# One semaphore per embedding gather, and a wait for two of them ahead of each transpose

## What was changed

Each of the 26 gathers of a tile gets a semaphore of its own, where a group of 6 or 8 shared one. TensorE no longer waits once per group for all of the group's gathers; ahead of each transpose it waits for the two gathers whose columns it reads, after the waits for the PSUM bank.

```diff
-        gathered = [sem(f"gathered{g}") for g in range(NG)]
+        gathered = [sem(f"gathered{f}") for f in range(CATE)]
...
                             in_offset=bass.IndirectOffsetOnAxis(
                                 ap=idx[:, par, field_at(f):field_at(f) + 1], axis=0),
-                        ).then_inc(gathered[g], 16)
+                        ).then_inc(gathered[f], 16)
...
             def transpose_group(x, g, first=False):
                 a, b = GROUPS[g]
-                n = 16 * 2 * (b - a)
-                pe.wait_ge(gathered[g], n * x + n)
                 if g >= 2:
                     pe.wait_ge(ts_lo, NG * x + g - 1)
                 elif not first:
                     all_taken(x - 1)
                 for kt in range(a, b):
+                    for f in (2 * kt, 2 * kt + 1):
+                        pe.wait_ge(gathered[f], 16 * x + 16)
                     last = nc.tensor.transpose(t_bank(g)[:, (kt - a) * P:(kt - a + 1) * P],
                                                xb[:, kt * P:(kt + 1) * P], ident[:, :])
                 last.then_inc(trans_ready, 1)
```

## What the kernel has to compute

```python
cont_emb = emb_table[:13][None, :, :] * conts[:, :, None]
cate_emb = emb_table[cates]                      # (2048, 26, 64)
cc = jnp.concatenate([cont_emb, cate_emb], axis=1)
gram = jnp.einsum('bfd,bgd->bfg', cc, cc)
pairs = gram[:, ROWS, COLS]                      # 741 pairs
X = jnp.concatenate([cont_emb.reshape(B, -1), cate_emb.reshape(B, -1), pairs], axis=1)
X = relu(layernorm(X @ W1 + b1, ln1_g, ln1_b))
X = relu(layernorm(X @ W2 + b2, ln2_g, ln2_b))
return sigmoid(X @ Wout + bout)
```

## Where the time went without the edit

| | |
|---|---|
| median of 3 runs | 834.81 us (834.26 to 836.5) |
| profiled execution | 835.49 us, its span 833.7 us |
| TensorE matmul busy | 773.8 us (93%) |
| VectorE / ScalarE / GpSimd busy | 479.6 / 500.7 / 508.7 us |
| GpSimd's 416 gathers (L459) | 429.4 us busy, mean 1032 ns |
| chain that ended last | PE 83%, POOL 7%, issue 6% |
| mean granted TensorE clock | 0.971 of full speed |

### Its profile

How to read it: one execution, slowest core, us unless ns; L and a number is a source line. 1 busy time by engine, 2 the same in 40 slices (tenths; PEclk the granted TensorE clock), 3 DMA queues, 4 the chain that set the end, 5 groups by cost and what they waited for, 6 DMA issues and landing times.

```text
span 833.7 us, 11403 instructions
## 1 busy us (share of the span) xinstructions
PE 773.8 (93%) x3775; PEld 636.0 (76%) x3775; DVE 479.6 (58%) x954; ACT 500.7 (60%) x831; POOL 508.7 (61%) x456
## 2 busy tenths in 40 slices
PE   6458779999999999999999999999999999999994
PEld 1346568888888888887888878888777888888883
DVE  2446355546565465654656546565466666655666
ACT  0565735765857658576585765857667554445441
POOL 5776167777777777777777777777400243344433
PEclk9779987999999999999999999999999999999998
DMA  9999328576585665748658476674864210111000
GB/s 266 166 147 73 58 45 50 51 27 49 28 48 51 25 48 26 49 49 26 48 26 48 50 25 47 27 49 50 93 203 152 76 51 26 50 50 50 25 1 0
DMA packets 28285, 50.64 MB, mean 61 GB/s; under 512 B 12477, under 2 KB 12733, under 8 KB 28263
## 3 DMA queue, kind: packets, MB, share of 16 engines
q0 software_dynamic: 15536, 15.33, 41.2%
q1 hardware_dynamic: 9991, 26.32, 10.2%
q10 hardware_dynamic: 2736, 8.71, 2.6%
HBM read 41.93 MB, written 8.40 MB: 60 GB/s over the span
## 4 chain that ended last, share of the span: by engine, by line
PE 83%; POOL 7%; issue 6%; DVE 2%; DMA 1%; ACT 1%; POOLq 0%; DVEq 0%
PE acc L496 23%; PE acc L497 22%; PE acc L498 22%; POOL xb L459 6%; PE tr L538 4%; PE gr L575 3%; PE tr L575 3%; PE tr L521 2%; PE gr L521 1%; DMA raw_lo<-in_L_rec_W,rows_sb 1%; PE tr L673 1%; PE gr L673 1%; POOL raw_lo L445 1%; PE tr L547 1%; PE gr L554 1%
## 5 line engine op out<-in xcount | busy, mean ns | idle before, releaser
L459 POOL DMA_INDIRECT xb<-in_L_rec_emb_table,idx x416 | 429.4, 1032 | 134.2 <-issue 129.4
L496 PE MATMUL acc<-w_hi,x_hl 128*128 128x512 f32 x416 | 174.9, 420 | 26.8 <-DVE w_lo L1001 19.3
L497 PE MATMUL acc<-w_lo,x_hl 128*128 128x512 f32 x416 | 165.9, 399 | 0.0
L498 PE MATMUL acc<-w_hi,x_hl 128*128 128x512 f32 x416 | 165.7, 398 | 0.0
L479 POOL TENSOR_TENSOR raw_lo<-raw_lo,raw_hi 128x1024 f32<-128x1024 f32 x15 | 35.9, 2391 | 155.0 <-ACT raw_lo L896 155.0
L745 ACT CAST g_move<-x_hl 64x384 fp32r<-64x384 f32 (+1 forms) x192 | 125.7, 654 | 2.2
L496 PEld LDWEIGHTS acc<-w_hi,x_hl 128*128 128x128 f32 x416 | 80.3, 193 | 48.2 <-DVE w_lo L1001 20.7
L496 PE MATMUL acc<-w_hi 128*128 128x512 f32 x256 | 101.0, 395 | 1.4 <-DVE raw_lo L1187 1.4
L742 ACT CAST g_still<-x_hl 64x384 fp32r<-64x384 f32 (+1 forms) x96 | 99.4, 1035 | 2.1
L498 PE MATMUL acc<-w_hi,w_lo 128*128 128x512 f32 x256 | 99.7, 390 | 0.0
L497 PE MATMUL acc<-w_lo,w_hi 128*128 128x512 f32 x256 | 99.7, 389 | 0.0
(11 more groups left out here) (111 smaller groups left out, 1180.0 us busy)
## 6 DMA issues: line engine op xcount, KB each, us to landing
h_scratch<-h_row ACTq DMA_DIRECT2D x16, 512.0 KB
raw_hi<-h_scratch SPq DMA_DIRECT2D x16, 512.0 KB, 3.7
raw_lo<-in_L_rec_W SPq DMA_DIRECT2D x26, 256.0 KB, 13.4
xb<-in_L_rec_emb_table,idx POOLq DMA_INDIRECT x416, 5.4
raw_lo<-in_L_rec_W SPq DMA_DIRECT2D x8, 512.0 KB, 4.4
raw_hi<-in_L_rec_W SPq DMA_DIRECT2D x6, 512.0 KB, 7.2
raw_lo<-in_L_rec_W SPq DMA_DIRECT2D x10, 104.0 KB
raw_hi<-in_L_rec_b SPq DMA_DIRECT2D x1, 512.0 KB, 3.9
```

The source lines that it names most:

```text
L459: nc.gpsimd.indirect_dma_start(out=xb[:, f * DIM:(f + 1) * DIM], out_offset=None, in_=emb, in_offset=bass.IndirectOffsetOnAxis(ap=idx[:, p ...
L496: nc.tensor.matmul(o, a, w, start=first, stop=False)
L497: nc.tensor.matmul(o, a, v, start=False, stop=False)
L498: return nc.tensor.matmul(o, b, w, start=False, stop=last)
```

## Forecast, written ahead of the run

TensorE was taken to set the pace, busy 93% of the span. From 834.8 us, 0.2 was taken off for the first tile and 4 added for exposed waits, giving 838.6 us, with a range of 833.8 to 851 us.

## Measured

The edit hardly moved the run time (+0.32%).

The changed kernel took 838.96 us (median of 32 runs, 835.03 to 842.31), the kernel before 836.29 us in the same series (32 runs, 833.0 to 840.11). The ratio is 1.0032, 95% interval 1.002 to 1.0044: slower by 2.7 us (836.29 x 0.0032), interval 1.7 to 3.7 us.

The account below looks back on a forecast made before the run.

Parts of the forecast that it names:

- the place of the loss: Group 0's transposes, behind the stop for the dots: eight waits added there, partly exposed, 3 to 7 us in all.
- its highest chance: Whole kernel: slower by over 0.3% had 0.56, within 0.3% had 0.36, faster by over 0.3% had 0.08.
- Fifteen stops: Group 0's stop for the dots: 0.2 to 0.45 us exposed for each of 15 tiles, 3 to 7 us.
- That finer waits had nothing to gain: TensorE's gather waits: 2.8 us charged once, in the first tile; finer waits gain 0 to 0.5 us.
- That groups 1 to 3 hide their waits: Transposes of groups 1 to 3: queued matmuls cover the met waits, which cost next to nothing.
- the way to 850 us: Waits between short transposes also show in groups 1 to 3, another 0.2 to 0.3 us each; no separate chance given.
- The way to 834.4 us: TensorE's queue covers all 22 added waits and the first tile's gain remains, so not slower; no separate chance given.
- The price of a wait, some 0.06 us,: Head of a tile: three met waits stretch the stride from 0.23 to 0.40 us, some 0.06 us each by estimate.

Follow-up runs that it names:

- the double dose: The changed kernel plus two long met waits ahead of each of group 0's four transposes, behind the stop; ratio 1.0096 to the kernel before, period 35.50 us.

## Looking back

### Why the prediction was right

The forecast was 838.6 us by a loss of 3.8 us over the then known 834.8; measured were 838.96 us, and a loss of 2.7 us (1.7 to 3.7) over the 836.29 us of the same series. The direction held, and so did the place of the loss: the sequencer's work behind the one stop for the dots. What each instruction costs there and how many stops pay it were both wrong, and the errors cancelled in part. That 838.6 lies so near to 838.96 is luck: the loss was 1.1 us too large and the base 1.5 us too low. Whether the loss is over 0.3%, to which the forecast gave its highest chance, isn't settled: the interval is 0.2 to 0.44%.

**The main cause.** In each tile TensorE has to stop, ahead of group 0's transposes, until ScalarE and VectorE have taken the dots. In the loop the changed kernel leaves a register operation and a semaphore instruction behind that stop, where the sequencer has nothing queued ahead to hide them, and one more semaphore instruction ahead of each later transpose. From the dots taken to the first weight load it is 0.32 us instead of 0.11, and the four transposes take 0.43 to 0.48 us instead of 0.38; the period of a tile grows from 34.80 to 35.08 us, which is 3.35 us over the twelve stops of the loop. With only group 0's waits made fine the period was 35.06 us; with the single old wait just moved behind the stop it was 34.92 us, with no instruction added; with all 26 waits kept but group 0's put ahead of the stop it was 34.93 us; with four more semaphore instructions behind the stop it was 35.50 us. So the number of waits in the tile doesn't tell the cost; the instructions left behind the stop do.

**Fifteen stops** were charged in the forecast, and twelve pay. At the stops ahead of the transposes of tiles 2 and 3, whose wait values are constants, the same order of waits leaves no register operation behind the release, and the gap is 0.07 and 0.08 us (0.11 and 0.12 before). Twelve stops at 0.28 us make 3.35 us, inside the measured 1.7 to 3.7; fifteen would make 4.2, outside it.

**That finer waits had nothing to gain** was right: TensorE waited for a gather once, 2.8 us in the first tile. That wait fell to 0.2 us (with 1.2 us for g_still now showing ahead of it), and nothing of it reached the end that could be shown: with the first tile alone made fine the ratio was 0.9996 (0.9974 to 1.0018), and the wait for the split of W1 ended at 46.34 us as against 46.30. The forecast allowed 0.2 us for it.

**That groups 1 to 3 hide their waits** was right, and the way to 850 us with it ruled out: group 1's transposes still follow the last matmul at 0.23 us, and the 15 added waits in the three groups brought 0.02 us to the period (35.08 against 35.06). The way to 834.4 us, by which queued work covers all 22 added waits, failed at group 0.

**The price of a wait, some 0.06 us,** gave 0.2 to 0.45 us a tile, and 0.28 was measured, but its basis was wrong in two ways. First, the row it was read from, 0.40 us from the last matmul of one tile to the first of the next (307.65 to 308.05) in the kernel before, isn't three met waits. The rows beside it:

```profile
307.31 0.69 DVE L986 TENSOR_TENSOR x_hl<-tr,x_hl 128x512 fp32r<-128x512 f32 x1 [1.43 <-ACT x_hl L736]
...
308.05 0.19 PEld L496 LDWEIGHTS acc<-w_hi,x_hl 128*128 128x128 f32 x1 [0.43 <-DVE x_hl L986]
```

VectorE writes the low part of x_hl until 308.00 us, and the weight load is released by it; the waits view of weight loads has this releaser 14 times. It was a real wait for data, taken for a cost of issue. Second, eight waits aren't eight instructions: two ahead of a transpose became one semaphore instruction, with the other wait held by the transpose. Each instruction between the release and the first load cost about 0.10 us (gaps of 0.11, 0.22, 0.32 and 0.41 us for one, two, three and four), of which the trace shows 51 ns, or 37 ns for a register operation. The charge was eight waits at 0.06 us. Measured are two more instructions ahead of the first load, 0.21 us, and three between the transposes, 0.05 to 0.10 us together. That the size came out right is luck.

The Trainium skill, "Perfetto Trace Analysis", section "Per-instruction lifecycle: what the profiler-reported window actually captures", says that for a sequencer's own instruction only its execution is in the profiled window, with fetch, decode and the semaphore wait outside. The trace agrees in the loop, where instructions shown at 51 ns follow each other at 0.10 us and the one that waits for the dots is shown only behind their being taken. It differs at the stops with constant values: ahead of tile 3's transposes a semaphore instruction is shown at 2825 ns, the time of the wait included.

**What stays open.** The two kinds of stop differ in the source only in whether the wait values are constants; that the register operation is what keeps the waits from sharing an instruction is argued from that, and no run tried it alone. The stretch ahead of tile 3 varies by microseconds from run to run (the changed kernel's profiled execution was granted a clock of 0.55 there from 72 to 84 us, the one before 1.00); whether the change does anything in it wasn't separated. And no kernel with all 26 waits and the period of before was obtained: with group 0's waits ahead of the stop 0.13 us remained, which is put down to the two waits for the dots standing in two instructions, but wasn't removed.

### What to carry to other kernels

In this kernel a wait that is always met was free while queued work covered the sequencer, and each sequencer instruction that was left once the engine came out of a real stop cost about a tenth of a microsecond. So count those instructions in the queue's rows, not the waits in the source, and let the wait that really blocks come last, with everything that is already met, and the register arithmetic of the wait values, ahead of it. Splitting a wait into finer ones pays only where the waits view shows that wait to be long and often; one look at it, 2.8 us once, told that this one had nothing to give.

### What the runs showed that I had not expected

- The order of waits alone costs time: with one wait moved behind the stop, and 11403 instructions in both traces, the period grew by 0.12 us. The wait value's register operation (37 ns in the trace) had moved from well ahead of the stop to behind it. Where the wait's value was a constant, the same order cost nothing (gap 0.07 us).
- Ten waits ahead of one transpose were laid out so that the two waits for the dots, one instruction before, stood in two: 0.22 instead of 0.11 us. An added wait didn't bring them together again.
- The forecast 35.5 us of the double dose came out at 35.50 from a wrong sum (eight at 51 ns, measured four at about 0.10 us); a total that fits doesn't prove its terms.
